# Loading x and Wq by two queues, with chunk 0 in two transfers

## What was changed

Chunk 0 of `xq_raw` is loaded in two transfers, the first block of Wq with the tokens (columns 0 to 639) and then the other three blocks of Wq (columns 640 to 1023), each with a semaphore of its own. Chunk 2 follows on SP. Chunks 1 and 3 are issued by ACT, which waits for DVE's random bits first. What reads the last three blocks of chunk 0 waits for the new semaphore.

```diff
+        wq_rest_loaded, out_stored = sem("wq_rest_loaded"), sem("out_stored")
...
         def sync_program(sp):
-            for c in range(DC):
-                sp.dma_start(xq_raw[:, c, :], xT_Wq[c]).then_inc(xq_loaded[c], 16)
+            sp.dma_start(xq_raw[:, 0, 0:MIDDLE], xT_Wq[0][:, 0:MIDDLE]).then_inc(xq_loaded[0], 16)
+            sp.dma_start(xq_raw[:, 0, MIDDLE:], xT_Wq[0][:, MIDDLE:]).then_inc(wq_rest_loaded, 16)
+            sp.dma_start(xq_raw[:, 2, :], xT_Wq[2]).then_inc(xq_loaded[2], 16)
             sp.dma_start(bqk_col[:, :, :], bqk).then_inc(bqk_loaded, 16)
...
+            act.wait_ge(bits_done, 1)
+            for c in (1, 3):
+                act.dma_start(xq_raw[:, c, :], xT_Wq[c]).then_inc(xq_loaded[c], 16)
+
             for c, first, last in xq_act:
-                act.wait_ge(xq_loaded[c], 16)
+                act.wait_ge(wq_rest_loaded if c == 0 and first == SECOND else xq_loaded[c], 16)
                 hi_of(xq_hi[:, c, first:last], xq_raw[:, c, first:last], xq_hi_done)
...
                 if c < 2:
                     dve.wait_ge(xq_loaded[c], 16)
                     for first, last in ((QUARTER, MIDDLE), (MIDDLE, SECOND)):
+                        if c == 0 and first == MIDDLE:
+                            dve.wait_ge(wq_rest_loaded, 16)
                         nc.vector.tensor_copy(xq_hi[:, c, first:last], xq_raw[:, c, first:last]).then_inc(xq_hi_dve_done, 1)
```

More of the change, by code:

```diff
@@ L107, in xattn_program @@
         bqk_loaded, bv_loaded, rows_loaded = sem("bqk_loaded"), sem("bv_loaded"), sem("rows_loaded")
-        out_stored = sem("out_stored")
+        wq_rest_loaded, out_stored = sem("wq_rest_loaded"), sem("out_stored")
         xq_hi_dve_done = sem("xq_hi_dve_done")
```

## The program it belongs to

```python
# x, ctx: (16, 256, 512) float32; Wq, Wk, Wv: (512, 512); bq, bk, bv: (512,)
Q = jnp.einsum('bqd,de->bqe', x, Wq) + bq
K = jnp.einsum('bkd,de->bke', ctx, Wk) + bk
V = jnp.einsum('bkd,de->bke', ctx, Wv) + bv
scores = jnp.einsum('bqe,bke->bqk', Q, K)
attn = jax.nn.softmax(scores, axis=-1)
out = jnp.einsum('bqk,bke->bqe', attn, V) + x
```

## The kernel as it stood

| what | value |
|---|---|
| time, median of 3 runs | 55.75 us (54.63 to 56.41) |
| the profiled execution's own time | 55.0 us |
| its span on the slowest core (core 6) | 53.4 us |
| spans of the other cores | 52.4 to 53.0 us |
| granted TensorE clock | 0.995 to 1.000 |
| busy share PE, DVE, ACT, POOL | 93%, 68%, 53%, 33% |
| chain that ended last, by engine | PE 73%, DMA 18%, ACT 2%, the rest 1% or less each |
| median from issue to landing, xq chunks / ck chunks | 8.0 us / 11.9 us |

### Profiler output for the unedited kernel

How to read it: one execution, slowest core, us unless ns; L and a number is a source line. 1 busy time by engine, 2 the same in 40 slices (tenths; PEclk the granted TensorE clock), 3 DMA queues, 4 the chain that set the end, 5 groups by cost and what they waited for, 6 DMA issues and landing times.

```text
span 53.4 us, 763 instructions; the slowest of 8 cores (52.4 to 53.4 us)
## 1 busy us (share of the span) xinstructions
PE 49.4 (93%) x272; PEld 42.8 (80%) x272; DVE 36.3 (68%) x59; ACT 28.1 (53%) x51; POOL 17.6 (33%) x18
## 2 busy tenths in 40 slices
PE   4999799988999999999999999999999999999910
PEld 3799488847878888888889988889999999888900
DVE  0300769109998989803999999999920769996830
ACT  4500514077829996007899995925918597400000
POOL 4000000000000000547999384183999079100000
PEclk9999999999999999999999999999999999999999
DMA  0389896999999898999200000000000000002764
GB/s 0 71 313 273 193 279 193 272 320 377 307 328 288 328 301 146 126 317 377 113 0 0 0 0 0 6 0 0 0 0 12 0 0 0 0 0 107 285 243 150
DMA packets 2579, 7.65 MB, mean 143 GB/s; under 512 B 400, under 2 KB 656, under 8 KB 2448
## 3 DMA queue, kind: packets, MB, share of 16 engines
q1 hardware_dynamic: 2576, 7.61, 48.0%
HBM read 6.56 MB, written 1.05 MB: 142 GB/s over the span
## 4 chain that ended last, share of the span: by engine, by line
PE 73%; DMA 18%; ACT 2%; SPq 1%; DVE 1%; issue 1%; DVEq 0%
PE bank L461 19%; DMA xq_raw<-in_xT_Wq_dram 18%; PE bank L470 7%; PE bank L405 7%; PE bank L404 7%; PE bank L406 7%; PE bank L448 5%; PE bank L447 5%; PE bank L444 5%; PE bank L472 4%; PE bank L426 2%; ACT xq_hi L191 2%; PE bank L432 2%; PE bank L429 2%; PE bank L480 2%; SPq L135 1%
## 5 line engine op out<-in xcount | busy, mean ns | idle before, releaser
L282 DVE TENSOR_TENSOR xq_lo<-xq_raw,xq_hi 128x512 fp32r<-128x512 f32 (+2 forms) x14 | 11.6, 859 | 2.7 <-ACT xq_hi L191 2.5
L191 ACT CAST xq_hi<-xq_raw 128x512 fp32r<-128x512 f32 (+2 forms) x14 | 8.1, 619 | 7.9 <-DMA xq_raw<-in_xT_Wq_dram 7.9
L157 POOL TENSOR_TENSOR xq_raw<-xq_raw,ck_raw 128x512 f32<-128x512 f32 x1 | 1.3, 1287 | 20.5 <-DVE xq_raw L317 20.5
L470 PE MATMUL bank<-k_both,q_hi 128*128 128x512 f32 x16 | 5.7, 399 | 0.0
L282 DVE TENSOR_TENSOR ck_lo<-ck_raw,ck_hi 128x1024 fp32r<-128x1024 f32 x4 | 4.8, 1224 | 0.4 <-ACT ck_hi L191 0.4
L191 ACT CAST ck_hi<-ck_raw 128x1024 fp32r<-128x1024 f32 x4 | 4.1, 1050 | 1.2 <-DMA ck_raw<-in_cT_Wk_dram 1.2
L448 PE MATMUL bank<-ck_hi,ck_lo 128*128 128x512 f32 x12 | 4.7, 390 | 0.0
L447 PE MATMUL bank<-ck_lo,ck_hi 128*128 128x512 f32 x12 | 4.7, 390 | 0.0
L472 PE MATMUL bank<-k_both,q_lo 128*128 128x256 f32 x16 | 4.5, 281 | 0.0
L163 POOL TENSOR_TENSOR x_bv<-x_rows,bv_rows 128x512 f32<-128x512 f32 x3 | 4.3, 1438 | 0.0
L426 PE MATMUL bank<-xq_hi 128*128 128x512 f32 x12 | 3.4, 408 | 0.7 <-DVE xq_hi L296 0.4
(11 more groups left out here) (90 smaller groups left out, 132.5 us busy)
## 6 DMA issues: line engine op xcount, KB each, us to landing
xq_raw<-in_xT_Wq_dram SPq DMA_DIRECT2D x4, 512.0 KB, 8.0
ck_raw<-in_cT_Wk_dram SPq DMA_DIRECT2D x4, 512.0 KB, 11.9
wv_raw<-in_Wv_dram SPq DMA_DIRECT2D x1, 1024.0 KB, 18.0
x_rows<-in_x_dram SPq DMA_DIRECT2D x1, 1024.0 KB, 19.7
out_dram<-out_rows SPq DMA_DIRECT2D x3, 256.0 KB, 2.1
bv_rows<-in_bv_dram SPq DMA_DIRECT2D x1, 256.0 KB, 17.7
out_dram<-out_rows SPq DMA_DIRECT2D x2, 128.0 KB, 2.0
bqk_col<-in_bqk_dram SPq DMA_DIRECT2D x1, 4.0 KB, 9.8
```

The costliest lines, as they stand in the source:

```text
L191: nc.scalar.copy(hi, raw).then_inc(done, 1)
L282: nc.vector.tensor_tensor(lo, raw, hi.bitcast(F32), ALU.subtract).then_inc(done, 1)
L470: nc.tensor.matmul(s_bank[k][:, :], q_hi[:, c, cols(k)], k_both[:, :, c, keys], start=c == 0, stop=False, skip_group_check=True)
```

## On the chip

| what | before | changed |
|---|---|---|
| time, median of 6 executions | 55.86 us (54.63 to 56.41) | 58.05 us (57.71 to 62.67) |
| ratio | | 1.059, 95% interval 1.051 to 1.066: slower |
| the profiled execution's own time | 55.0 us | 58.04 us |
| spans of the eight cores | 52.4 to 53.4 us | 53.4 to 56.7 us |

The kernel is slower by 5.9%.

What follows compares the result with a forecast made beforehand. Before 12.16 us the landing of the four chunks of x and Wq was taken to bound the kernel, then TensorE to the last store. Half of a 0.8 us loss gave 55.75 + 0.4 = 56.15 us, range 54.9 to 57.1.

Steps and rivals of the forecast that it cites:

- A second queue brings no bytes sooner, it reorders them: Loading of x and Wq: transfer engines are the limit, at shares of 0.73 and 0.98, so bytes are only reordered.
- The first 320 KB of chunk 0 land 0.7 us earlier, so TensorE starts earlier: Start of TensorE's products: gain of perhaps 0.7 us (3/8 of 2.0 us), then a longer wait for chunk 1 or 2.
- Sharing makes each of chunks 1, 2 and 3 land 1.0 us later, and the context chunks earlier: Input landings: evenly shared engines move about half a later chunk first, +1.0 us each; earlier context chunks pay nothing.
- The cost is 1.0 us less 0.2 us of slack, halved to 0.4 us: TensorE's input wait: chunk 3 ready at 14.79, wanted at 15.01; +0.8 us, half taken for uneven sharing and other cores' slack.

## Looking back

### Why the prediction was wrong

The prediction was 56.15 us, in a range of 54.9 to 57.1, most likely within 2% of before, with a chance of 0.23 for slower by over 2%. The kernel took 58.05 us against 55.86, a ratio of 1.059. The main cause: chunks 1 and 2 of x and Wq are issued within 0.2 us of each other by different engines, the transfer engines move both queues' packets side by side, and the last parts of chunk 1, the next thing that TensorE needs, land 1.6 us later on the mean of the cores (9.0 us against 7.4), on the worst core at 10.5 us instead of 8.3. On the core that ended last TensorE waited 2.7 us for chunk 1, and its granted clock was at half behind that wait, which cost another 1.6 us.

About 1.0 of the 1.6 us belong to the second queue. With chunks 1 to 3 all on ACT's queue and SP's queue held until chunk 1 had landed, chunk 1 landed at 8.0 us and the kernel took 1.007 times the time of before. The rest came with the split too: with chunk 0 in two transfers and all of them issued by SP, chunk 1 landed at 8.1 us.

A second, smaller cause is no wait for a chunk. In the changed kernel a load of 8 KB of instructions falls into the last store, which then takes 2.8 us on the mean of the cores instead of 2.0. It is not in the loss of the core that ended last in the profile (2.15 us against 2.10), but on the mean of the cores it is 0.8 of 2.1 us. In four profiles that load started 0.8 to 1.4 us behind the store's issue, and the store took 2.7 to 3.1 us on the mean. In the four others it did not fall into the store, and the store took 2.0 to 2.1 us. No run moves that load alone, so this rests on the agreement of the eight profiles.

Point by point:

- **A second queue brings no bytes sooner, it reorders them: right.** From 4 to 8 us core 5, the one that ended last, moved 0.97 MB by one queue before and 0.97 MB by two after.
- **The first 320 KB of chunk 0 land 0.7 us earlier, so TensorE starts earlier: half right.** The tokens landed 0.8 us earlier, but TensorE was still in its warm-up matmuls until about 5.5 us on most cores. Its first product of chunk 0 came at 5.4 us on the mean of the cores against 5.7 before. With the split alone and one queue the kernel took 1.011 times the time of before (1.002 to 1.021), so it was not faster.
- **Sharing makes each of chunks 1, 2 and 3 land 1.0 us later, and the context chunks earlier: right in kind, wrong in size.** The three land 1.6, 1.0 and 0.3 us later on the mean. The chunk that lost most was the one needed first. The first context chunk did not come earlier, it landed at 13.6 us against 13.2.
- **The cost is 1.0 us less 0.2 us of slack, halved to 0.4 us: this step failed.** It took its slack from chunks 2 and 3, which were tight before on the profiled core, and set no price on the wait for chunk 1. Chunk 1 had little room. Before the change TensorE began its products at 8.6 us on the mean, and so needed chunk 1 half a microsecond earlier, at 8.1, for its cast; it had landed at 7.4. In the change chunk 1 landed at 10.4 us on the core that ended last, and its wait of 2.7 us is the last input wait of that core's chain. Nor was there a reason to halve: the time is that of the slowest of eight cores, and the spread of chunk 1 grew (7.8 to 10.5 us, from 6.6 to 8.3), so the worst core counts and not the mean.
- **The clock was left out, and so was the last store.** The store's 0.8 us on the mean is told above. As to the clock: behind a wait of 2.5 to 2.7 us the granted clock of the core that ended last fell from 1.00 to 0.50, which is 1.2 GHz instead of 2.4. Two cores of one execution price it. Core 5 waited 2.69 us and lost its clock, core 7 waited 2.48 us and kept it. Windows from 10 to 16 us, core 5 and then core 7 (the number before the DMA share is the clock):

```profile
10.00:12.00 2.00, 1.10 (x5) 0.94 (x6) 1.61 (x4) 1.61 (x4) 0.00 (x0) 0.96 1.01 304
12.00:14.00 2.00, 2.00 (x6) 1.59 (x5) 2.00 (x4) 1.06 (x3) 0.00 (x0) 0.50 0.97 301
14.00:16.00 2.00, 2.00 (x7) 1.55 (x6) 1.56 (x3) 1.66 (x2) 0.00 (x0) 0.69 1.08 356
```
```profile
10.00:12.00 2.00, 0.97 (x4) 0.81 (x5) 1.48 (x4) 1.48 (x3) 0.00 (x0) 1.00 1.10 341
12.00:14.00 2.00, 2.00 (x10) 1.68 (x10) 2.00 (x4) 1.16 (x2) 0.00 (x0) 1.00 0.99 258
14.00:16.00 2.00, 2.00 (x11) 1.65 (x10) 1.55 (x3) 1.73 (x2) 0.00 (x0) 1.00 1.00 330
```

From the first product of chunk 1 to the first of the K projection core 5 took 20.77 - 10.90 = 9.87 us and core 7 19.29 - 11.03 = 8.26 us: 1.6 us for the clock. For core 5, against the same core before, the sum is then 0.5 us earlier start, 2.7 us of wait and 1.6 us of clock: 3.8 us, and 3.9 were measured at the start of the K projection. The Trainium skill, page "TensorE: Matmul & The Clock Gate", section "What's actually happening", has half clock as the default and activity as what releases it, and the windows agree (0.50 behind the wait, 1.00 again from 16 us).

With 12 unused matmuls in the gap the clock stayed at 1.00, and on a core that started chunk 1 at 10.72 us the K projection began at 19.00 instead of 20.77. The whole kernel took 1.041 times the time of before, where the change took 1.059 in one set of executions and 1.044 in another. That difference is small in part because the last store took 3.1 us on the mean of the cores there, against 2.15 us on the core that ended last in the change. TensorE's last matmul ended at 52.2 us on the slowest core, against 53.9 in the change.

What stays open: why the split alone lets chunk 1 land at 8.1 us instead of 7.4 (it is issued at 1.64 us instead of 1.16, and by 5 us 0.76 MB had been moved on the mean of the cores instead of 0.89, but no run separates the two). Open too is why a wait of 2.48 us kept the clock on one core and one of 1.88 us, with the split alone, lost it on another, and why the load of instructions moved. A change that keeps the new order of issue but spaces chunks 1 and 2 was not tried.

### What to carry to other kernels

Where transfers are wanted one after the other and the transfer engines are already busy, keep them in one queue, in the order of need; a second queue lets a later chunk take time from the next one, and the semaphore waits for the slowest of 16 parts. Price the reordering at the first consumer that has no slack behind it, on the slowest core, and not at the chunk that was tight before. If the result is an idle TensorE, look at the granted clock behind the gap: it can cost more than half of the wait again. Look at the end of every core as well as at the stage that was changed: here the last store grew by 0.8 us on the mean, for a reason that the change did not aim at.

### What the runs showed of the hardware

- Two queues of one core are served side by side (0.35 MB of one and 0.10 MB of the other in the same 2 us). What was issued 0.3 us ahead on one queue came mostly first: with chunk 2 issued by SP 0.3 us ahead of chunk 1 on ACT's queue, it landed whole at 7.1 us and chunk 1 at 9.0; with a context chunk issued at 2.1 us beside chunks on ACT's queue, chunk 1 was hardly touched (8.1 us against 8.0) and chunk 3 landed at 14.6 us instead of 11.8. With chunk 1 issued only 0.2 us ahead of chunk 2 on the other queue, it landed at 9.0 us.
- The 16 parts of one 512 KB transfer landed over 5 us (5.4 to 10.4) where another queue was busy, and over 2.5 us (5.2 to 7.6) on the same core with one queue.
- Where TensorE had two gaps on nearly all cores between 12 and 18 us (chunks 2 and 3 late), two to eight cores had a mean granted clock of 0.88 in all six executions, in the profiled one 0.81 from some 22 us to the end. With the same chunks in time, one execution of ten had two cores at a mean clock of 0.84. Why is not shown.
- A load of 8 KB of instructions beside the last store of 128 KB held one of the store's 16 parts back: it landed 0.6 to 1.0 us behind the next to last on the mean in the four profiles where the two met, and 0.01 to 0.03 us behind it in the four where they did not.
